# Splitting the first load and reordering the opening of an eight-core attention block, with four late query heads moved from ScalarE to VectorE and POOL

**Profiler page.** How to read it: one execution, slowest core, us unless ns; L and a number is a source line. 1 busy time by engine, 2 the same in 40 slices (tenths; PEclk the granted TensorE clock), 3 DMA queues, 4 the chain that set the end, 5 groups by cost and what they waited for, 6 DMA issues and landing times.

```text
span 170.0 us, 3541 instructions; the slowest of 8 cores (166.7 to 170.0 us)
## 1 busy us (share of the span) xinstructions
PE 147.2 (87%) x1212; PEld 134.0 (79%) x1212; DVE 111.5 (66%) x311; ACT 105.9 (62%) x292; POOL 76.7 (45%) x78
## 2 busy tenths in 40 slices
PE   0398997999999999999879999999978979599960
PEld 0277997999999988999868999899967958365730
DVE  0243879779789788475649677887622039998842
ACT  3123695865965957433573986567537827999910
POOL 0055075734724738948049279700008989200001
PEclk9999999999999999999999999999999999999995
DMA  4999977999773769600995344076000000000000
GB/s 108 261 289 271 286 269 219 298 305 329 288 223 126 278 213 261 239 0 0 264 337 193 110 123 97 30 287 272 0 0 4 0 2 0 0 2 4 4 0 31
DMA packets 8657, 25.60 MB, mean 151 GB/s; under 512 B 1088, under 2 KB 1344, under 8 KB 8384
## 3 DMA queue, kind: packets, MB, share of 16 engines
q1 hardware_dynamic: 8496, 25.11, 46.0%
q10 hardware_dynamic: 144, 0.28, 0.8%
HBM read 25.25 MB, written 0.13 MB: 149 GB/s over the span
## 4 chain that ended last, share of the span: by engine, by line
PE 53%; ACT 16%; DMA 12%; DVE 9%; issue 4%; POOL 3%; POOLq 0%; SPq 0%; ACTq 0%; DVEq 0%
ACT wqo_ring L639 7%; PE Ob L1008 5%; DMA wkv_ring<-wkv_dram 4%; PE Qb L974 4%; DMA wqo_ring<-wo_dram 4%; DMA first<-first_dram 4%; DVE prob L690 3%; PE PTb L997 3%; PE Kb L916 3%; PE Kb L917 3%; PE Kb L918 3%; PE Vb L916 3%; PE Vb L918 3%; PE Vb L917 2%; POOL wkvl L370 2%
## 5 line engine op out<-in xcount | busy, mean ns | idle before, releaser
L370 POOL TENSOR_TENSOR wkvl<-wkv_ring,wkvh 128x1024 fp32r<-128x1024 f32 (+1 forms) x15 | 34.6, 2307 | 40.7 <-ACT wkvh L510 33.4
L548 ACT ACTIVATE prob<-Sb,nmax 128x257 f32<-128x257 f32 x32 | 14.9, 472 | 12.1 <-DVE nmax L682 12.0
L494 ACT ACTIVATE keys_hi<-Kb 128x512 fp32r<-128x512 f32 x16 | 9.6, 599 | 17.8 <-PE Kb L918 14.6
L690 DVE TENSOR_SCALAR prob<-prob,rsum 128x256 f32<-128x256 f32 x32 | 19.8, 660 | 0.6
L1008 PE MATMUL Ob<-PT,values 128*128 128x128 f32 x128 | 17.3, 278 | 1.3 <-ACT PT L556 1.3
L916 PE MATMUL Kb<-cTh,wkvl 128*128 128x256 f32 x60 | 17.5, 292 | 0.9 <-POOL wkvl L370 0.9
L916 PE MATMUL Vb<-wkvh,cTl 128*128 128x256 f32 x60 | 17.9, 299 | 0.0
L974 PE MATMUL Qb<-hT,wqo_ring 128*128 128x128 f32 x128 | 16.9, 275 | 0.6 <-ACT hT L561 0.6
L1008 PEld LDWEIGHTS Ob<-PT,values 128*128 128x128 f32 x128 | 15.6, 192 | 1.9 <-ACT PT L556 1.8
L917 PE MATMUL Kb<-cTl,wkvh 128*128 128x256 f32 x60 | 16.9, 282 | 0.0
L918 PE MATMUL Kb<-cTh,wkvh 128*128 128x256 f32 x60 | 16.8, 280 | 0.0
(11 more groups left out here) (164 smaller groups left out, 423.9 us busy)
## 6 DMA issues: line engine op xcount, KB each, us to landing
wkv_ring<-wkv_dram SPq DMA_DIRECT2D x13, 768.0 KB, 6.5
wqo_ring<-wq_dram SPq DMA_DIRECT2D x16, 256.0 KB, 7.1
wqo_ring<-wo_dram SPq DMA_DIRECT2D x16, 256.0 KB, 5.5
wkv_ring<-w_dram SPq DMA_DIRECT2D x2, 1024.0 KB, 8.0
wkv_ring<-wkv_dram SPq DMA_DIRECT2D x4, 256.0 KB, 8.0
wkv_ring<-wkv_dram SPq DMA_DIRECT2D x2, 512.0 KB, 9.3
rows<-rows_dram SPq DMA_DIRECT2D x1, 832.0 KB, 9.9
gw<-gw_dram SPq DMA_DIRECT2D x1, 640.0 KB, 5.6
```

The source lines that it names most:

```text
L370: pool.tensor_tensor(wkvl[i][:, part], wkv[J % RAW_KV][:, part], wkvh[i][:, part].bitcast(F32), ALU.subtract).then_inc(wkv_lo, 1)
L548: act.activation(prob[:, h, :], Sb[h][:, 0:T1], ACT.Exp, bias=nmax[:, h:h + 1], accum_out=sums[:, h:h + 1]).then_inc(exp_done, 1)
L690: ins = dve.tensor_scalar(prob[:, h, 0:S], prob[:, h, 0:S], rsum[:, h:h + 1], None, ALU.mult)
```

**Starting point.**

| | before |
|---|---|
| median of 3 runs | 172.05 us (172.02 to 172.08) |
| profiled execution, its own time | 171.83 us |
| its span on the slowest core | 170.0 us (cores 166.7 to 170.0) |
| granted clock of TensorE, mean of each core | 0.984 to 0.993 |
| TensorE busy | 147.2 us, 87% |
| VectorE / ScalarE / POOL busy | 111.5 / 105.9 / 76.7 us |
| stage 0 to 8 us: TensorE busy, DMA rate | 0.80 us, 174 GB/s |
| stage 8 to 20 us | 11.40 us, 282 GB/s |
| stage 35 to 62 us | 27.00 us, 238 GB/s |
| stage 146 to 160 us: ScalarE, VectorE, TensorE busy | 14.00, 12.96, 12.05 us |
| first load (512 KB) / `small` (270 KB), issue to landing | 6.4 / 6.6 us |

**Task.**

```
# x (4, 256, 256), ctx (4, 256, 256), all float32
for i in (1, 2):                                  # two layers of 16 heads of 128
    h = layer_norm(x)
    q = h @ wq[i] + bq[i]; k = ctx @ wk[i] + bk[i]; v = ctx @ wv[i] + bv[i]
    k, v = append(k, bias_k[i]), append(v, bias_v[i])   # a learned 257th key and value
    x = x + softmax(q @ k.T / sqrt(128)) @ v @ wo[i] + bo[i]
x = x + gelu(layer_norm(x) @ w_fc1 + b_fc1) @ w_fc2 + b_fc2
# last: grouped attention, 32 query heads of 8 over 8 key/value heads
q, k, v = x @ Wq + bq, ctx @ Wk + bk, ctx @ Wv + bv
y = softmax(q @ k.T / sqrt(8) + mask) @ v @ Wo + bo
return layer_norm(y + x) * gamma + beta
```

**Patch.** The first load (context and the key weights of job 0) is laid out by head and comes in two parts with a semaphore each; `small` moves from ScalarE's queue to third place on SyncE's. The value weights of job 1, its rows, and the key and value weights of job 3 become loads of their own. Job 3 is split in halves as jobs 1 and 2 are, its keys by VectorE, its values by POOL; the output weights of group 0 are rounded and split later. The turn of x stands between the two halves of the first values. In the grouped attention, the queries of heads 4 to 7 are no longer written by ScalarE (four) and corrected by VectorE (four): VectorE adds the bias to all four in one operation, and POOL rounds and subtracts in one operation each.

```diff
-HALVED = (1, 2)
+HALVED = (1, 2, 3)
 def early_splits(G):
-        return [G + 3]
+        return [G + 3] if G else []
...
 # SyncE, the loads
-            sp.dma_start(first[:, :], first_d).then_inc(first_in, 16)
+            sp.dma_start(first[:, 0:FIRST], first_d[:, 0:FIRST]).then_inc(first_in, 16)
+            sp.dma_start(first[:, FIRST:], first_d[:, FIRST:]).then_inc(first_in1, 16)
+            sp.dma_start(small[:, :], small_d).then_inc(small_in, 16)
             sp.dma_start(wkv[0][:, half:NKV], wkv_d[0][:, half:NKV]).then_inc(wv0_in, 16)
             load_wq(0)
             sp.dma_start(wkv[1][:, 0:half], wkv_d[1][:, 0:half]).then_inc(wk1_in, 16)
+            sp.dma_start(wkv[1][:, half:NKV], wkv_d[1][:, half:NKV]).then_inc(wv1_in, 16)
+            sp.dma_start(wkv[0][:, NKV:NPKV], wkv_d[0][:, NKV:NPKV]).then_inc(row0_in, 16)
             load_wq(1)
-            sp.dma_start(wkv[0][:, NKV:NPKV], wkv_d[0][:, NKV:NPKV]).then_inc(row0_in, 16)
-            sp.dma_start(wkv[1][:, half:NPKV], wkv_d[1][:, half:NPKV]).then_inc(wkv_in[1], 16)
+            sp.dma_start(wkv[1][:, NKV:NPKV], wkv_d[1][:, NKV:NPKV]).then_inc(wkv_in[1], 16)
             sp.dma_start(wkv[2][:, 0:half], wkv_d[2][:, 0:half]).then_inc(wk2_in, 16)
             sp.dma_start(wkv[2][:, half:NPKV], wkv_d[2][:, half:NPKV]).then_inc(wkv_in[2], 16)
+            sp.dma_start(wkv[0][:, 0:half], wkv_d[3][:, 0:half]).then_inc(wk3_in, 16)
             load_wq(2)
-            load_wkv(3)
-            for G in range(RAW_QO):
+            load_wo(0)
+            sp.wait_ge(v_done, 1)
+            sp.wait_ge(vrow_ready, 1)
+            sp.dma_start(wkv[0][:, half:NPKV], wkv_d[3][:, half:NPKV]).then_inc(wkv_in[0], 16)
+            for G in range(1, RAW_QO):
                 load_wo(G)
...
 # POOL: the row of job 0 comes after the split of job 1
+                if J == 1:
+                    pool.wait_ge(row0_in, 16)
+                    value_row(0)
                 value_row(J)
...
             for k in range(4, KVH):
                 key_blocks(k)
+            pool.wait_ge(rest_sum, 1)
+            pool.tensor_copy(QT[:, 4:KVH, :], q_rest).then_inc(rest_hi, 1)
+            pool.wait_ge(rest_hi, 1)
+            lower = slice(P // 2, P)
+            pool.tensor_tensor(QT[lower, 4:KVH, :], q_rest[lower], QT[lower, 4:KVH, :].bitcast(F32),
+                               ALU.subtract).then_inc(rest_lo, 1)
...
 # ScalarE, group 0
-                if G < LAST:
+                if 0 < G < LAST:
                     output_weights_hi(G)
                 if G == 0:
                     value_weights_hi(2)
+                    key_weights_hi(3)
                 ...
                 if G == 0:
                     turned_out(G)
+                    output_weights_hi(G)
+                    value_weights_hi(3)
...
-                if k == 0:
-                    for j in range(4, KVH):
-                        grouped_query_hi(j)
...
 # VectorE, group 0
-                if G < LAST:
+                if 0 < G < LAST:
                     output_weights_lo(G)
+                if G == 0:
+                    key_weights_lo(3)
                 for kind, J in mid:
                     if kind == after:
                         (key_lo if kind == "K" else value_out)(J)
+                if G == 0:
+                    output_weights_lo(G)
...
             mask_and_max(1)
+            dve.wait_ge(gq_done, query_place(KVH - 1)[2])
+            dve.tensor_tensor(q_rest, Ob[:, :].rearrange("p (k q) -> p k q", k=4),
+                              over_columns(cols[:, C_GQ + 4:C_GQ + KVH], 4, Q), ALU.add).then_inc(rest_sum, 1)
             for k in range(KVH):
                 if k + 2 < KVH:
                     mask_and_max(k + 2)
-                if k == 0:
-                    for j in range(4, KVH):
-                        grouped_query_lo(j)
...
 # TensorE
-                for h in range(HG):
+                for h, landed_h in enumerate((first_in, first_in1)):
+                    pe.wait_ge(landed_h, 16)
...
-            first_values()
+            first_values(0)
             turn_x(0)
+            first_values(1).then_inc(v_done, 1)
             query(0)
...
-                pe.wait_ge(gq_lo, k + 1)
+                if k < 4:
+                    pe.wait_ge(gq_lo, k + 1)
+                else:
+                    pe.wait_ge(rest_lo, 1)
```

More of the change, by code:

```diff
@@ L123, in build @@
         cT = first[:, 0:KC * S].rearrange("p (k t) -> p k t", k=KC)
-        wk0 = first[:, KC * S:]
+        wk0 = first[:, KC * S:].rearrange("p (h k c) -> p h k c", h=HG, k=KC)
+        FIRST = KC * S + KC * K
         cTh, cTl = sb("cTh", [P, KC, S], F32R), sb("cTl", [P, KC, S], F32R)
@@ L168, in build @@
         values_flat = values[:, :, :, :].rearrange("p j t c -> p (j t c)")
+        q_rest = values_flat[:, 0:4 * Q].rearrange("p (k q) -> p k q", k=4)
         gPT = [values_flat[:, (i + 1) * NPT:(i + 2) * NPT].rearrange("p (t c) -> p t c", t=TC) for i in range(2)]
@@ L187, in build @@
         PTb_flat = PTb[:, :, :, :].rearrange("p a b q -> p (a b q)")
-        small_in, first_in, rows_in = sem("small_in"), sem("first_in"), sem("rows_in")
+        small_in, first_in, first_in1, rows_in = sem("small_in"), sem("first_in"), sem("first_in1"), sem("rows_in")
         mask_in, gmask_in = sem("mask_in"), sem("gmask_in")
@@ L195, in build @@
         wv0_in, wk1_in, wk2_in, row0_in = sem("wv0_in"), sem("wk1_in"), sem("wk2_in"), sem("row0_in")
+        wv1_in, wk3_in = sem("wv1_in"), sem("wk3_in")
         wk_hi, wk_lo = sem("wk_hi"), sem("wk_lo")
@@ L217, in build @@
         gq_done, gq_hi, gq_lo = sem("gq_done"), sem("gq_hi"), sem("gq_lo")
+        rest_sum, rest_hi, rest_lo = sem("rest_sum"), sem("rest_hi"), sem("rest_lo")
         g_scored, g_masked, g_exp, g_turned = sem("g_scored"), sem("g_masked"), sem("g_exp"), sem("g_turned")
@@ L281, in load_wkv @@
             def load_wkv(J):
[L283 to L289, removed]
+                if J - RAW_KV in HALVED:
+                    sp.wait_ge(wk_lo, J - RAW_KV)
+                sp.wait_ge(wkv_lo, J - RAW_KV)
                 sp.wait_ge(vrow_ready, J - RAW_KV + 1)
@@ L441, in _ @@
             learned_keys(0)
-            pool.wait_ge(row0_in, 16)
-            value_row(0)
             for J in HALVED:
@@ L496, in key_weights_hi @@
             def key_weights_hi(J):
-                act.wait_ge((wk1_in, wk2_in)[J - 1], 16)
-                act.activation(wkvh[J][:, 0:KC * GC], wkv[J][:, 0:KC * GC], ACT.Copy).then_inc(wk_hi, 1)
+                act.wait_ge((wk1_in, wk2_in, wk3_in)[J - 1], 16)
+                act.activation(wkvh[J % SPLIT_KV][:, 0:KC * GC], wkv[J % RAW_KV][:, 0:KC * GC],
+                               ACT.Copy).then_inc(wk_hi, 1)
             def value_weights_hi(J):
-                act.wait_ge(*landed(J))
-                act.activation(wkvh[J][:, KC * GC:NKV], wkv[J][:, KC * GC:NKV], ACT.Copy).then_inc(wkv_hi, 1)
+                if J == 1:
+                    act.wait_ge(wv1_in, 16)
+                else:
+                    act.wait_ge(*landed(J))
+                act.activation(wkvh[J % SPLIT_KV][:, KC * GC:NKV], wkv[J % RAW_KV][:, KC * GC:NKV],
+                               ACT.Copy).then_inc(wkv_hi, 1)
             def weights_hi(J):
@@ L562, in h_turned @@
                                bias=cols[:, offset:offset + 1]).then_inc(h_out, 1)
-            act.dma_start(small[:, :], small_d).then_inc(small_in, 16)
             act.wait_ge(first_in, 16)
@@ L763, in key_weights_lo @@
                 dve.wait_ge(wk_hi, J)
-                dve.tensor_tensor(wkvl[J][:, 0:KC * GC], wkv[J][:, 0:KC * GC], wkvh[J][:, 0:KC * GC].bitcast(F32),
-                                  ALU.subtract).then_inc(wk_lo, 1)
+                dve.tensor_tensor(wkvl[J % SPLIT_KV][:, 0:KC * GC], wkv[J % RAW_KV][:, 0:KC * GC],
+                                  wkvh[J % SPLIT_KV][:, 0:KC * GC].bitcast(F32), ALU.subtract).then_inc(wk_lo, 1)
             key_weights_lo(1)
@@ L920, in first_keys, with first_values @@
             def first_keys():
-                for h in range(HG):
+                for h, landed_h in enumerate((first_in, first_in1)):
+                    pe.wait_ge(landed_h, 16)
                     for kc in range(KC):
-                        ins = pe.matmul(Kb[:, h, :], wk_at(wk0, kc, h), cT[:, kc, :], start=(kc == 0), stop=(kc == KC - 1))
+                        ins = pe.matmul(Kb[:, h, :], wk0[:, h, kc, :], cT[:, kc, :], start=(kc == 0), stop=(kc == KC - 1))
                 ins.then_inc(k_done, 1)
[L927 to L933, removed]
+            def first_values(t):
+                for kc in range(KC):
+                    ins = pe.matmul(Vb[:, t, :], cT[:, kc, t * P:(t + 1) * P], wv_at(wkv[0], kc),
+                                    start=(kc == 0), stop=(kc == KC - 1))
+                return ins
             def key_job(J):
@@ L1054, in turn_grouped_keys @@
                 ins.then_inc(kx_turned, 1)
-            pe.wait_ge(first_in, 16)
```

(8 more changed lines are left out.)

**Estimate beforehand.** The prediction took TensorE's waits to bound the opening and full ScalarE the end: 1.6 + 0.7 + 0.9 + 1.0 = 4.2 us off 172.05, less some for late loads, gave 168.2 us, range 166.8 to 170.4.

**Outcome.** The edit saved 2.8% of the run time.

The changed kernel takes 166.94 us (median of 4, 166.72 to 167.69) against 172.06 us for the kernel before beside it: 0.972 of its time, 95% interval 0.970 to 0.975, so 5.1 us less by the medians (4.8 by the ratio) where 3.85 were forecast. The profiled execution took 167.07 us, 4.8 us less than that of before. Disturbed executions, with one die at a lower granted clock, are left out of all ratios here and of the times of the experiments; of the run with the turn of x moved, two executions were left and no ratio.

What follows compares the result with a forecast made beforehand.

Steps and rivals of the forecast that it cites:

- The first load lands 1.6 us earlier because it is smaller and alone: Opening: first part of 384 KB, nothing sharing the way, releases TensorE at 5.6 us instead of 7.20, 1.6 us earlier.
- The small inputs keep their place, and nothing else holds the opening: Opening: small inputs stay behind 782 KB; TensorE waits for the first load and then for almost nothing else.
- The turn between the halves is worth 0.7 us: Between turn of x and first query: second half of first values fills the 0.98 us; 0.7 us counted.
- Job 3's wait of 0.9 us goes: Before job 3's keys: the 0.9 us wait for POOL's split goes, the split being halved and done by VectorE.
- What is won at the start is kept, less some of it for late loads: To 62 us TensorE is busy without a gap, keeping the gain; some lost to loads of jobs 3, 4, fourth query.
- the deduction of 0.35 us: Part of the 4.2 us sum expected lost to loads of jobs 3 and 4 and of the fourth query: 0.35 us.
- The late queries give 1.0 us: Near the end, where ScalarE is full: removing its queries of heads 4 to 7 (1.12 us) gives about 1.0 us.
- POOL's two operations need 1.3 us each and end a little late: After the last key block: they end about 148.2 us, fifth head's scores near 147.9; ScalarE doesn't see the short wait.
- The way to the slower side: Late first load, reordered loads stalling job 3 or 4, POOL's late split: together about 172.8 us; chance of slower 0.08.

**Why the forecast was right in its direction and too small.**

The main cause of the 5.1 us is that TensorE waits less at the start: 3.1 us of the slowest core's gain stand by the keys of job 3 (26.99 us before, 23.91 after, profiled executions). Most of it hangs on ScalarE, which works in order and no longer stands at a late load in front of the roundings that TensorE needs next, and on job 3 being split in halves. With the first output weights alone put back into their old places, the changed kernel took 0.998 of the time before: its whole gain was gone (a part of that because the load then also landed 1.1 us later than before, at 21.2 us). With job 3 in one piece alone it took 0.985. The earlier start is needed too, but the new place of the small inputs, which come no longer beside the first load, is the smaller part: with them alone put back the changed kernel still took 0.976, and with them alone moved the kernel before gained 1.8 us at the first keys, 0.3 at job 3's keys, and took 0.995 of its time. The late queries give another 1.0 us on every core, and the rest of the slowest core's gain came with its loads and the tail. Two things were not run: the new places of job 3 and of the output weights in the kernel before, and the old place of job 1's value weights in the changed one, at which ScalarE had also stood (up to 2.4 us).

By the medians of the eight cores the gain was 2.4 us at the first scores, 3.3 at job 3's keys, 3.1 at the first grouped query and 4.4 at the last matmul; the forecast added up to 2.3, 3.2, 2.85 and 3.85. So no step failed; the end of the sum was too small.

Point by point:

- *The first load lands 1.6 us earlier because it is smaller and alone.* Under-sized: it landed at a median of 4.4 us instead of the 5.6 estimated, 2.4 earlier than before. Four kernels tell the two reasons apart. Alone, 512 KB landed at 5.0 us and 384 KB at 4.4; beside the small inputs they landed at 6.7 and 6.1. Being alone was worth 1.7 us, being smaller 0.6. The forecast's line through two landings (253 KB per us and 4.1 us fixed) had been drawn through loads that shared the way with a second queue; at that rate the landing at 4.4 us leaves 2.9 us for the fixed part, so the 4.1 probably held that sharing.
- *The small inputs keep their place, and nothing else holds the opening.* They did, but the next load, the first value weights, then held TensorE by up to 1.3 us on four of the eight cores. So of 2.4 us at the first keys 2.0 us were left at the first values (10.35 to 8.39 us by the medians). On the slowest core the wait was 1.03 us, and all eight matmuls of the first values started 0.43 us apart: two rows of four took 3.98 us where the eight had taken 3.00 on the slowest core before.
- *The turn between the halves is worth 0.7 us.* About right: of the 0.98 us that the forecast read as time to fill only 0.60 was idle, and that is what went, from 0.60 us on every core to a median of 0.02; with the turn behind both halves it was 0.60 again. In the changed kernel three cores still waited 0.4 to 0.9 us at this place, and from the first values to the first query only 0.4 us were gained by the medians. That the opening came out at 2.4 us against 1.6 + 0.7 = 2.3 forecast is therefore luck: 0.75 us more at the load, 0.4 lost at the next load, 0.3 less behind it.
- *Job 3's wait of 0.9 us goes.* It did, for the reason given: from the first scores to job 3's keys 9.92 us before, 8.90 after. But the forecast took it for one term among four. It was the gate of all that is ahead of it: in four kernels with the output weights in their old places job 3's keys came 5.6 to 6.6 us behind their landing (20.1 to 25.75, 19.9 to 25.49, 21.2 to 27.74, 22.5 to 28.69), whether the first scores started at 15.8 us or at 14.0. Without this part of the change the other terms of the opening would have been worth next to nothing.
- *What is won at the start is kept, less some of it for late loads.* From job 3's keys to the first grouped query takes 110.44 us before and 110.58 after by the medians, so the first half held, and the deduction of 0.35 us is one step that made the forecast time too long. The slowest core even gained 0.37 us there (111.29 to 110.92), on loads of the second layer that land at other times on other cores. Its sum: 3.08 by job 3's keys, 0.37, 1.00 from the first grouped query to the last matmul, 0.31 behind it, 4.8 us of span.
- *The late queries give 1.0 us.* Right, 1.0 by the stage's length on the cores whose clock stayed full (26.09 to 25.08 us). Not foreseen: TensorE's wait there shrank from 1.99 us to 0.98, and the fall of its clock, which cost three cores of the kernel before 0.5 us, was seen on none; so the stage gave 1.3 us at the last matmul by the medians.
- *POOL's two operations need 1.3 us each and end a little late.* The rounding took 0.61 us, the subtraction 1.28; they ended at 144.06 us, ahead of the scores at 144.57, and nothing waited.

The way to the slower side, that the reordered loads stall jobs 3 or 4, did not come. The danger lay in the old order instead: with the output weights put back alone, the new opening lost 5.3 us by job 3's keys.

**What to carry to other kernels.**

A load that nothing else can start without should have the way to itself: put what can wait behind it on the same queue instead of beside it on another (here the urgent load came 1.7 us earlier), and look at both landings. Before an earlier start is counted as gain, follow the in-order engine that feeds it: an instruction that waits for a late load holds all that stands behind it (ScalarE's stood for up to 3.8 us here), so first move that wait behind the work that is already possible. And terms that end in the same wait are not added: try each alone and all together.

**What was not expected of the hardware.**

- An idle TensorE costs twice. After 3.54 us without work the granted clock was 0.50 (1.2 GHz) for the next 2 us at least, with 256-column matmuls starting every 0.21 us instead of 0.12. With the wait itself this moved job 3's keys by 5.3 us by the medians, for a load that landed 3.0 us later (21.2 against 18.2 us).
- The clock also fell, to 0.86 to 0.88 over 12 us, on some cores after a wait of about 2 us late in the kernel, and stayed full on others of the same run with the same program and the same wait of 1.99 us; in the changed kernel, whose wait there is 0.98 us, it was full on all eight.
- In the opening matmuls of 256 columns started 0.43 us apart at first and 0.22 us from some point on, and that point lay on different matmuls on different cores; the granted clock reads 1.00 throughout, so the profile doesn't name the cause.
- POOL's rounding copy of 128x512 took 0.61 us, half of its subtraction of 64x512 (1.28 us).
